# A decoder layer on Trainium2: last keys scored first and masked beside the value products, and values spread in one run

## The chip, the cores and the metric

The kernel runs on one core of a Trainium2 chip. The metric is device time in microseconds (us), from one execution to the next of the same program; the median of the runs counts, and lower is better. Engines are called by what they do: TensorE multiplies matrices, VectorE and ScalarE work elementwise and read its results (PSUM), GpSimd does elementwise work between SBUF tiles, and SyncE issues transfers.

## The reference: what is computed

A decoder layer with its normalisations behind the sums, on `x` of 32 batches x 56 tokens x 256:

```
x = layernorm(x + self_attention(x, Wq, Wk, Wv, Wo))   # 16 heads of 16, one key head, causal
x = layernorm(x + cross_attention(x, ctx, ctx))        # 16 heads of 16, 1500 keys per batch
x = layernorm(x + mixture(x, ...))                     # 8 low-rank experts, 2 chosen per token
```

The change lies in the cross attention alone. There the context (32 x 1500 x 256) is both keys and values, without a projection:

```
scores = einsum('bhqd,bhkd->bhqk', qh, kh) / sqrt(16)
causal = ki <= qi + (1500 - 56)                        # only the last 55 keys can be masked
scores = where(causal, scores, -10000.0)
out = einsum('bhqk,bhkd->bhqd', softmax(scores), vh)
```

## The kernel before

The cross attention goes through the 32 batches two at a time: a loop pass `i` takes the batches 2i (`par` 0) and 2i+1 (`par` 1). The first and the last pass are written out, the 14 between them are a hardware loop. A batch is 12 rounds (`h`, called half rounds in the code). A round takes one third of the keys (500, as four tiles of 125) and four of the 16 heads, in two pairs, each in 32 rows of TensorE. In the order `half_round` gives, the third is `h % 3`; so rounds 2, 5, 8 and 11 hold the last keys, and are called last-key rounds here.

A round on TensorE (`body` in the tensor block) is, in this order:

- **turn** (`turn_max`, line 696), in rounds 4 and 10 only: it transposes the negated row maxima that the shift of rounds 6 and 0 needs. It waits for GpSimd (`split`, lines 601 and 604), which splits each maximum into two numbers, and GpSimd waits for VectorE's `largest` (line 813).
- **maxima scores** (`maxima_scores`, line 687): two products 112 x 500, query by key, for a round nine rounds ahead, each into one of three banks in a ring. VectorE reduces each to a row maximum (`maximum`, line 802; in last-key rounds also line 804 for the masked tail). A score waits until the bank three units earlier in the ring is free (`bank_free`).
- **keys** (`keys`, line 716): eight products, four tiles of 125 keys by two pairs, into the two score banks of the round.
- **values** (`values`, line 746): 16 products of the probabilities of round h-2 with the spread values.
- **shift** (`shift`, line 732): it adds the negated maxima to all scores. In a last-key round it first waits for VectorE's `mask` (lines 819 and 823), which writes -10000 over the masked scores of the last tile (tile 3). ScalarE then takes the exponential (line 908).

VectorE takes, per round: first maximum, mask (last-key rounds), largest (rounds 3 and 9), second maximum, and in rounds 6 to 10 of the first batch the steps of the previous pass's output (reciprocal, division, sum, statistics, variance, normalising).

GpSimd (`body` in its block) works off a fixed list for each pass: the splits (four), the power that makes a standard deviation of the variance (`deviation`, line 619; the variance comes in round 8 of the first batch), the queries, and the spreading of the values (`widen`). `widen` copies the natural context `ctxN` into `ctx_ones`, where a column block of ones stands beside each head's values; it is done in six pieces, each of two instructions (lines 613 and 615). Its transfer is issued by SyncE behind the keys of the same batch, and that issue waits for the shift of round 11 (`load_natural`, line 99).

## Time and profile before

| | us |
|---|---|
| median of 3 runs | 1816.47 |
| lowest and highest run | 1812.13 and 1821.13 |
| the profiled execution, its own time | 1818.34 |
| its span, first to last instruction | 1816.5 |

| engine | busy us | share of the span |
|---|---|---|
| TensorE, products | 1415.5 | 78% |
| TensorE, weight loads (beside the products) | 1013.5 | 56% |
| VectorE | 1113.0 | 61% |
| ScalarE | 608.0 | 33% |
| GpSimd | 491.1 | 27% |

In the profile PE is TensorE, PEld its weight loads, DVE VectorE, ACT ScalarE, POOL GpSimd and SPq the queue of SyncE; PEclk is the clock that TensorE was granted, as a share of 2.4 GHz. A row of a timeline gives the start in us from the first instruction, the duration (of the merged group, from its first start to its last end), the engine, the line and the operation; in brackets the idle time before it and what ended it. One product of 32-bit numbers appears as two hardware rows, so a line's count is twice that of the code. The mean granted clock of this execution was 0.884.

### The profile page before, as it was taken

The page shows a single profiled execution, that of the slowest core. Times are in us where ns is not written, and L with a number is a line of the kernel's source. Part 1 is how long each engine was busy: PE and PEld are TensorE (multiplying, and loading weights), DVE is VectorE, ACT ScalarE, POOL GpSimd, SP SyncE. Part 2 cuts the span into 40 slices and gives each one's busy share as a digit, 9 for nine tenths or more (in the row PEclk, how much of TensorE's full clock was granted, in tenths as well). Part 3 has the DMA queues.
Part 4 walks back from the last instruction along what each step waited for, and adds up shares of the span by engine and source line. Part 5 has one row for each costly group of instructions (what it writes and reads, how often), then busy time and mean ns, then how long its engine had stood idle before and what let it go on. Part 6 is the DMA issues. An engine that isn't in the chain of part 4 may idle for free. (4 is left out here: it accounts for less than half of the span.)

```text
span 1816.5 us, 57965 instructions
## 1 busy us (share of the span) xinstructions
PE 1415.5 (78%) x23828; PEld 1013.5 (56%) x23828; DVE 1113.0 (61%) x2487; ACT 608.0 (33%) x949; POOL 491.1 (27%) x922
## 2 busy tenths in 40 slices
PE   5677588887887878788788787887767877877876
PEld 2444366676776667677677666775333534434433
DVE  1777466565565556556556555662487497586585
ACT  1233133333333333333333333333422424224221
POOL 2544222112121121211212112120044254253243
PEclk9777689898998999989899899998878988978987
DMA  7100013332322332333232233223310000000000
GB/s 211 38 0 0 1 49 109 109 99 71 122 87 95 114 93 90 97 110 99 71 122 87 95 114 93 90 79 117 93 35 1 11 0 1 11 0 0 10 1 11
DMA packets 68652, 119.77 MB, mean 66 GB/s; under 512 B 2508, under 2 KB 56908, under 8 KB 68300
## 3 DMA queue, kind: packets, MB, share of 16 engines
q1 hardware_dynamic: 68428, 116.28, 20.1%
q8 instruction: 202, 3.31, 0.8%
q14 instruction: 22, 0.18, 0.0%
HBM read 114.43 MB, written 1.84 MB: 64 GB/s over the span
## 5 line engine op out<-in xcount | busy, mean ns | idle before, releaser
L802 DVE TENSOR_REDUCE mx<-ps 112x1 f32<-112x500 f32 (+1 forms) x768 | 488.9, 653 | 416.0 <-PE ps L687 416.0
L908 ACT ACTIVATE probsT<-ps 125x896 f32<-125x896 f32 x384 | 352.2, 917 | 605.8 <-PE ps L732 602.3
L687 PE MATMUL ps<-ctxT,qbd 32*112 32x500 f32 x1536 | 491.0, 684 | 64.9 <-issue 43.6
L716 PE MATMUL ps<-qbd,ctxT 32*125 32x112 f32 x6144 | 456.1, 290 | 0.5 <-issue 0.5
L716 PEld LDWEIGHTS ps<-qbd,ctxT 32*125 32x125 f32 x6144 | 410.0, 199 | 3.2 <-issue 0.9
L732 PE MATMUL ps<-mT,sel 32*125 32x448 f32 x768 | 187.0, 483 | 77.7 <-DVE ps L823 77.3
L746 PE MATMUL ps<-probsT,ctx_ones 125*32 125x56 f32 x12288 | 242.2, 222 | 0.6 <-ACT probsT L908 0.5
L1231 PE MATMUL ps<-u_stacked,step 128*128 128x448 f32 x384 | 148.3, 476 | 83.0 <-DVE gated L1457 58.5
L746 PEld LDWEIGHTS ps<-probsT,ctx_ones 125*32 125x32 f32 x12288 | 183.0, 114 | 45.7 <-issue 8.0
L1442 DVE TENSOR_TENSOR weighted<-gated,we 128x448 f32<-128x448 f32 x192 | 205.4, 1071 | 0.5 <-PE ps L1214 0.5
L687 PEld LDWEIGHTS ps<-ctxT,qbd 32*112 32x112 f32 x1536 | 148.5, 185 | 98.1 <-issue 52.0
L1321 ACT ACTIVATE silu<-ps 128x448 f32<-128x448 f32 x192 | 103.9, 544 | 295.3 <-PE ps L1231 295.1
L1114 POOL TENSOR_TENSOR acc<-acc,weighted 128x448 f32<-128x448 f32 x144 | 165.6, 1151 | 111.3 <-DVE weighted L1442 111.3
L1231 PEld LDWEIGHTS ps<-u_stacked,step 128*128 128x128 f32 x384 | 71.2, 217 | 166.4 <-ACT silu L1321 92.6
L1457 DVE TENSOR_TENSOR gated<-silu,ps 128x448 f32<-128x448 f32 x192 | 117.6, 612 | 63.1 <-ACT silu L1321 62.0
L732 PEld LDWEIGHTS ps<-mT,sel 32*125 32x125 f32 x768 | 72.8, 186 | 118.5 <-DVE ps L823 96.7
L615 POOL COPY ctx_ones<-ctxN 125x480 f32<-125x480 f32 x192 | 111.9, 583 | 0.0
L1205 PE MATMUL ps<-x2T,w 128*128 128x448 f32 x192 | 103.5, 673 | 5.9 <-ACT silu L1321 5.2
L601 POOL TENSOR_TENSOR nm_split<-nm,unit 112x4 fp32r<-112x4 f32 x64 | 13.2, 206 | 342.5 <-DVE nm L813 342.2
L613 POOL TENSOR_TENSOR ctx_ones<-ctxN,unit 125x32 f32<-125x32 f32 x192 | 45.9, 239 | 159.9 <-DMA ctxN<-in_ctx 149.5
L619 POOL TENSOR_TENSOR rs<-va,mh 128x1 f32<-128x1 f32 x16 | 8.8, 548 | 224.5 <-DVE va L856 224.5
L1205 PEld LDWEIGHTS ps<-x2T,w 128*128 128x128 f32 x192 | 44.6, 239 | 41.8 <-issue 30.6
(143 smaller groups left out, 1340.4 us busy)
## 6 DMA issues: line engine op xcount, KB each, us to landing
ctxT<-in_ctxT SPq DMA_DIRECT2D x64, 750.0 KB, 4.5
ctxN<-in_ctx SPq DMA_DIRECT2D x32, 1500.0 KB
step_raw<-in_b13T SPq DMA_DIRECT2D x4, 768.0 KB, 5.0
acc<-in_b13T SPq DMA_DIRECT2D x4, 768.0 KB, 4.9
xT<-in_xT SPq DMA_DIRECT2D x1, 1792.0 KB, 9.3
X<-in_x SPq DMA_DIRECT2D x2, 896.0 KB
out<-ends SPq DMA_DIRECT2D x32, 56.0 KB
w<-in_w13T SPq DMA_DIRECT2D x1, 1536.0 KB, 8.4
```

Source lines behind the costliest of these rows:

```text
L615: nc.gpsimd.tensor_copy(cX[:, par, t, 1:H, 0:DH], nat[:, par, t, 1:H, :]).then_inc(s_cx, 1)
L687: nc.tensor.matmul(ps[0:PR, bank, 0:UN], qbd[rows, npar, k, :, :].rearrange("p h n -> p (h n)"), cT[rows, npar, k, u * UN:(u + 1) * UN], s ...
L716: last = nc.tensor.matmul(ps[0:KT, 2 * (h % 2) + j, t * PR:(t + 1) * PR], cT[rows, par, k, at:at + KT], qbd[rows, par, k, :, :].rearrange( ...
L732: nc.tensor.matmul(ps[0:KT, 2 * (h % 2) + j, 0:RG * PR], sel[rows, :], mT[rows, k:k + 1, :].to_broadcast([32, RG, PR]), start=False, stop= ...
L746: last = nc.tensor.matmul(ps[32 * c:32 * c + 32, O, (2 * k + rr) * T:(2 * k + rr + 1) * T], w, pT[:, h % 3, c // 2, t * PR + c % 2 * T:t * ...
L802: nc.vector.reduce_max(mx[:, p, u:u + 1], ps[0:PR, bank, 0:free], AX.X).then_inc(s_mx, 1)
L908: nc.scalar.activation(pT[:, h % 3, :, :], ps[0:KT, bank:bank + 2, 0:RG * PR], ACT.Exp).then_inc(s_ex, 1)
L1114: nc.gpsimd.tensor_tensor(acc[0:w, f, :], acc[0:w, f, :], wt[0:w, n % RING, :], ALU.add).then_inc(s_ac, 1)
L1205: nc.tensor.matmul(ps[:, hb(f) + v, 0:CT], w13[:, v, k, f * P:(f + 1) * P], xT[:, k, :, :, 0:T], start=(k == 0), stop=False, skip_group_ch ...
L1231: last = nc.tensor.matmul(ps[:, hb(f) + v, 0:CT], step13[:, v, e, f * P:(f + 1) * P], um[:, v, e, :], start=False, stop=True, skip_group_c ...
L1442: v.tensor_tensor(wt[:, n % RING, :], pg[:, n % 3, :], we[:, FE[n][1], :], ALU.mult).then_inc(s_wg, 1)
L1457: v.tensor_tensor(pg[:, n % 3, :], si[:, n % 2, :], ps[:, hb(f) + 1, 0:CT], ALU.mult).then_inc(s_pg, 1)
```

## The change

Three edits, all in the cross attention. In a last-key round TensorE now multiplies the keys of tile 3 first, then the values, then the maxima scores, and then the keys of tiles 0 to 2; these, not the shift, wait for the mask. VectorE masks ahead of its first maximum in such a round, no longer behind it. GpSimd does all six pieces of `widen` in one run ahead of the next split, where three stood ahead of it and three behind.

```diff
--- before.py
+++ after.py
@@ -619,23 +619,20 @@
                     nc.gpsimd.tensor_tensor(rs[:], va[:], mh[:], ALU.pow).then_inc(s_pw, 1)
 
                 def body(i, first, last):
-                    first_half, second_half = range(PIECES // 2), range(PIECES // 2, PIECES)
                     split(i, 1)
                     if not first:
                         deviation(i - 1)
                         pool.wait_ge(s_pv, i * 2 * HR)
-                    widen(i, 1, first_half)
+                    widen(i, 1, range(PIECES))
                     split(i, 2)
-                    widen(i, 1, second_half)
                     if not last:
                         pool.wait_ge(s_ma, i * 4 * HR + 2 * HR)
                         queries(i * 2 + 2, 0)
                     split(i, 3)
                     if not last:
                         pool.wait_ge(s_pv, i * 2 * HR + HR)
-                        widen(i + 1, 0, first_half)
+                        widen(i + 1, 0, range(PIECES))
                         split(i, 4)
-                        widen(i + 1, 0, second_half)
                         pool.wait_ge(s_ma, i * 4 * HR + 4 * HR)
                         queries(i * 2 + 3, 1)
 
@@ -703,21 +700,25 @@
                                                    aT[:, slot, :, :].rearrange("p b n -> p (b n)"), C("ident"))
                     last.then_inc(s_at, 1)
 
-                def keys(i, par, h):
+                def keys(i, par, h, tiles):
 
                     k, rr, g = half_round(h)
-                    if not (isinstance(i, int) and i == 0 and par == 0 and h < 2):
+                    last_first = g == NU - 1
+                    if last_first and 0 in tiles:
+
+                        pe.wait_ge(s_tm, i * 8 + par * 4 + h // NU + 1)
+                    elif not (isinstance(i, int) and i == 0 and par == 0 and h < 2):
 
                         pe.wait_ge(s_ex, i * 2 * HR + par * HR + h - 1)
-                    for t in range(4):
+                    for t in tiles:
                         for j in range(PG):
                             rows = slice(32 * (PG * rr + j), 32 * (PG * rr + j) + 32)
                             at = (g * 4 + t) * KT
                             last = nc.tensor.matmul(
                                 ps[0:KT, 2 * (h % 2) + j, t * PR:(t + 1) * PR], cT[rows, par, k, at:at + KT],
-                                qbd[rows, par, k, :, :].rearrange("p h n -> p (h n)"), start=(t == 0), stop=False,
+                                qbd[rows, par, k, :, :].rearrange("p h n -> p (h n)"), start=(t == (3 if last_first else 0)), stop=False,
                                 skip_group_check=True)
-                            if g == NU - 1 and t == 3:
+                            if last_first and t == 3:
                                 last.then_inc(s_st, 1)
 
                 def shift(i, par, h):
@@ -725,8 +726,6 @@
                     k, rr, g = half_round(h)
                     if g == 0 and rr == 0:
                         pe.wait_ge(s_mT, i * 4 + par * 2 + k + 1)
-                    if g == NU - 1:
-                        pe.wait_ge(s_tm, i * 8 + par * 4 + h // NU + 1)
                     for j in range(PG):
                         rows = slice(32 * (PG * rr + j), 32 * (PG * rr + j) + 32)
                         nc.tensor.matmul(ps[0:KT, 2 * (h % 2) + j, 0:RG * PR], sel[rows, :],
@@ -749,24 +748,32 @@
                                 start=(g == 0 and t == 0), stop=(g == NU - 1 and t == 3), skip_group_check=True)
                     last.then_inc(s_pv, 1)
 
+                def attend(i, par, h, first):
+                    if h >= 2:
+                        values(i, par, h - 2)
+                    elif not (first and par == 0):
+                        values(i - 1 + par, 1 - par, HR + h - 2)
+
                 def body(i, first, last_body):
                     for par in range(2):
                         for h in range(HR):
+                            if par == 0 and h == 0 and first:
+                                pe.wait_ge(s_sel, 2)
                             if h in MU and not (last_body and par == 1 and h == MU[1]):
                                 turn_max(i, par, h, first)
                             if (par, h) == (0, FIN) and not first:
                                 finish(i - 1, bank_free(i, (0, FIN, "f")))
+                            if h % NU == NU - 1:
+                                keys(i, par, h, (3,))
+                                attend(i, par, h, first)
                             if not (last_body and par == 1 and h >= LEAD):
                                 for j in range(PG):
                                     maxima_scores(i, par, h, j, first)
-                            if par == 0 and h == 0:
-                                if first:
-                                    pe.wait_ge(s_sel, 2)
-                            keys(i, par, h)
-                            if h >= 2:
-                                values(i, par, h - 2)
-                            elif not (first and par == 0):
-                                values(i - 1 + par, 1 - par, HR + h - 2)
+                            if h % NU == NU - 1:
+                                keys(i, par, h, (0, 1, 2))
+                            else:
+                                keys(i, par, h, (0, 1, 2, 3))
+                                attend(i, par, h, first)
                             shift(i, par, h)
 
                 pe.wait_ge(s_one, 3)
@@ -873,11 +880,11 @@
                         for h in range(HR):
                             scored = not (last_body and par == 1 and h >= LEAD)
                             for j in range(PG):
+                                if j == 0 and h % NU == NU - 1:
+                                    mask(i, par, h)
                                 if scored:
                                     maximum(i, par, h, j)
                                 if j == 0:
-                                    if h % NU == NU - 1:
-                                        mask(i, par, h)
                                     if h == LEAD:
                                         largest(i, 2 * par + 1)
                                     if h == LEAD + HR // 2 and not (last_body and par == 1):
```

TensorE, in the loop, first batch: the last-key round 2, up to the wait for the mask. `ctxT,qbd` are maxima scores, `qbd,ctxT` keys, `probsT,ctx_ones` values and `mT,sel` the shift. Before:

```order
L673 REGISTER_ALU
L687 MATMUL ps<-ctxT,qbd 112x500 [waits unit_max]
L673 REGISTER_ALU
L687 MATMUL ps<-ctxT,qbd 112x500 [waits unit_max]
L711 REGISTER_ALU
L716 MATMUL ps<-qbd,ctxT 125x112 [waits exp_ready]
L716 MATMUL ps<-qbd,ctxT 125x112 x7
L740 ISA
L746 MATMUL ps<-probsT,ctx_ones 32x56 [waits aT_ready,ctx_widened]
L746 MATMUL ps<-probsT,ctx_ones 32x56 x15
L729 ISA
L732 MATMUL ps<-mT,sel 125x448 [waits last_keys_masked]
```

and after:

```order
L717 MATMUL ps<-qbd,ctxT 125x112 [waits exp_ready]
L717 MATMUL ps<-qbd,ctxT 125x112
L739 ISA
L745 MATMUL ps<-probsT,ctx_ones 32x56 [waits aT_ready,ctx_widened]
L745 MATMUL ps<-probsT,ctx_ones 32x56 x15
L670 REGISTER_ALU
L684 MATMUL ps<-ctxT,qbd 112x500 [waits unit_max]
L670 REGISTER_ALU
L684 MATMUL ps<-ctxT,qbd 112x500 [waits unit_max]
L709 ISA
L717 MATMUL ps<-qbd,ctxT 125x112 [waits last_keys_masked]
L717 MATMUL ps<-qbd,ctxT 125x112 x5
```

Two of the eight keys products have moved to the front, the values come before the maxima scores, and the wait for the mask (`last_keys_masked`) has moved from the shift to the third of the keys products.

GpSimd, in the loop, first batch: `rs` is the power of the variance, `ctx_ones` the pieces of the spreading and `nm_split` the split that the turn of round 10 waits for. Before:

```order
L619 TENSOR_TENSOR rs<-va,mh 128x1 [waits va2_ready]
L626 ISA
L609 ISA [waits attended]
L613 TENSOR_TENSOR ctx_ones<-ctxN,unit 125x2x16 [waits cN1_loaded]
L615 COPY ctx_ones<-ctxN 125x2x15x16
L613 TENSOR_TENSOR ctx_ones<-ctxN,unit 125x2x16
L615 COPY ctx_ones<-ctxN 125x2x15x16
L613 TENSOR_TENSOR ctx_ones<-ctxN,unit 125x2x16
L615 COPY ctx_ones<-ctxN 125x2x15x16
L597 REGISTER_ALU
L601 TENSOR_TENSOR nm_split<-nm,unit 112x4 [waits m_turned,nm_ready]
L604 TENSOR_TENSOR nm_split<-nm,nm_split 112x4 [waits nm_high]
```

and after, from the fourth piece on (the three ahead of it stand behind `rs` as before):

```order
L613 TENSOR_TENSOR ctx_ones<-ctxN,unit 125x2x16
L615 COPY ctx_ones<-ctxN 125x2x15x16
L613 TENSOR_TENSOR ctx_ones<-ctxN,unit 125x2x16
L615 COPY ctx_ones<-ctxN 125x2x15x16
L613 TENSOR_TENSOR ctx_ones<-ctxN,unit 125x2x16
L615 COPY ctx_ones<-ctxN 125x2x15x16
L597 REGISTER_ALU
L601 TENSOR_TENSOR nm_split<-nm,unit 112x4 [waits m_turned,nm_ready]
L604 TENSOR_TENSOR nm_split<-nm,nm_split 112x4 [waits nm_high]
```

The split has moved behind the fourth, fifth and sixth piece. In the second batch of the pass the same has happened, without an `rs` ahead of the pieces.

## Rows read from the trace of the kernel before

**Rows 1.** Busy us (and instructions) of the engines in a stretch, granted clock, DMA share

```profile
215.00:1260.00 1045.00, 860.02 (x20864) 715.91 (x20864) 605.93 (x1715) 375.54 (x480) 196.12 (x590) 0.92 0.29 92
```

**Rows 2.** Waits: engine line waited for: us in total, times, longest us

```profile
POOL ctx_ones L613 <- DMA ctxN<-in_ctx: 149.5, 14, 11.8
...
PE ps L732 <- DVE ps L823: 77.3, 124, 0.7
```

**Rows 3.** TensorE's timeline: start us, us, line, operation, count [idle before]

```profile
619.60 0.47 PE L732 MATMUL ps<-mT,sel 32*125 32x448 f32 x2
...
619.90 0.48 PE L716 MATMUL ps<-qbd,ctxT 32*125 32x112 f32 x6
...
620.21 0.71 PE L716 MATMUL ps<-qbd,ctxT 32*125 32x112 f32 x10
620.85 0.60 PE L746 MATMUL ps<-probsT,ctx_ones 125*32 125x56 f32 x32
622.13 0.47 PE L732 MATMUL ps<-mT,sel 32*125 32x448 f32 x2 [0.67 <-DVE ps L823]
622.43 0.77 PE L687 MATMUL ps<-ctxT,qbd 32*112 32x500 f32 x2
622.65 0.47 PE L716 MATMUL ps<-qbd,ctxT 32*125 32x112 f32 x4
...
623.71 0.60 PE L746 MATMUL ps<-probsT,ctx_ones 125*32 125x56 f32 x32
624.24 0.46 PE L732 MATMUL ps<-mT,sel 32*125 32x448 f32 x2
```

**Rows 4.** VectorE's timeline in the same round

```profile
620.82 0.62 DVE L802 TENSOR_REDUCE mx<-ps 112x1 f32<-112x445 f32 x1 [0.60 <-PE ps L687]
...
621.52 0.06 DVE L819 MEMSET seen<- 128x1 f32 x1
...
621.98 0.61 DVE L802 TENSOR_REDUCE mx<-ps 112x1 f32<-112x445 f32 x1
...
624.14 0.17 DVE L813 TENSOR_REDUCE nm<-mx 112x4 f32<-112x20 f32 x1
```

**Rows 5.** GpSimd's timeline, first batch of a pass, rounds 8 to 10

```profile
638.55 0.55 POOL L619 TENSOR_TENSOR rs<-va,mh 128x1 f32<-128x1 f32 x1 [13.59 <-DVE va L856]
639.06 0.24 POOL L613 TENSOR_TENSOR ctx_ones<-ctxN,unit 125x32 f32<-125x32 f32 x1
...
640.70 0.58 POOL L615 COPY ctx_ones<-ctxN 125x480 f32<-125x480 f32 x1
641.24 0.20 POOL L601 TENSOR_TENSOR nm_split<-nm,unit 112x4 fp32r<-112x4 f32 x1
```

**Rows 6.** TensorE's timeline: last shift, turn, last-key shift; the second batch's turn

```profile
639.62 0.47 PE L732 MATMUL ps<-mT,sel 32*125 32x448 f32 x2
641.78 0.31 PE L696 MATMUL ps<-cst,nm_split 112*128 112x112 f32 x1 [1.69 <-POOL nm_split L604]
...
647.85 0.47 PE L732 MATMUL ps<-mT,sel 32*125 32x448 f32 x2 [0.70 <-DVE ps L823]
...
670.36 0.32 PE L696 MATMUL ps<-cst,nm_split 112*128 112x112 f32 x1 [0.24 <-POOL nm_split L604]
```

**Rows 7.** GpSimd's timeline, second batch of the pass

```profile
667.47 0.24 POOL L613 TENSOR_TENSOR ctx_ones<-ctxN,unit 125x32 f32<-125x32 f32 x1 [10.58 <-DMA ctxN<-in_ctx]
...
669.81 0.21 POOL L601 TENSOR_TENSOR nm_split<-nm,unit 112x4 fp32r<-112x4 f32 x1
```

**Rows 8.** SyncE's timeline: the issue of the natural context

```profile
649.04 0.29 SPq L99 DMA_DIRECT2D ctxN<-in_ctx  x1
```

**Rows 9.** Windows: first batch's turn to shift, second batch's, and after the stall

```profile
641.78:647.85 6.07, 5.37 (x107) 4.62 (x107) 2.86 (x9) 1.18 (x2) 2.11 (x6) 0.72 0.01 3
605.67:610.16 4.49, 3.85 (x107) 3.30 (x107) 2.54 (x8) 1.89 (x3) 2.11 (x6) 1.00 0.01 4
...
642.70:646.10 3.40, 3.40 (x63) 3.01 (x58) 1.59 (x3) 0.56 (x1) 1.19 (x3) 0.50 0.02 5
```

## Prediction

> **What bounds the kernel now.** I read first the busy time of one stage. The cross attention, which the change touches, lasts from about 215 to 1260 us [rows 1]: TensorE is busy 860 of 1045 us, VectorE 606, GpSimd 196. TensorE is the engine to follow there, and only what delays it costs time. Next I read who waited for whom [rows 2]: TensorE stood 77.3 us in front of the shift (line 732), in 124 of 128 last-key rounds, until VectorE had masked the last key tile, and GpSimd stood 149.5 us for the natural context. The first is what the change attacks. The second tells that, in half of the batches, the spreading of the values starts when a transfer lands.
>
> Then the timelines. In a last-key round at full clock [rows 3] one shift starts at 619.60 and the next at 622.13, 2.53 us later, with 0.67 us of it idle; the next round takes 624.24 - 622.13 = 2.11. VectorE [rows 4] starts the first reduction 1.22 us after the score product began (619.60 to 620.82), is free for the mask 0.70 later (621.52), and the shift starts 0.61 after that.
>
> Last, the queue of GpSimd. In the first batch of a loop pass [rows 5] it gets the variance (power at 638.55), spreads three pieces from 639.06 on, and only then splits the maximum, at 641.24. TensorE, whose last shift began at 639.62, stands 1.69 us for it before the turn at 641.78 [rows 6]. In the second batch [rows 7] the data lands at 667.47, three pieces follow, the split comes at 669.81, and TensorE turns at 670.36, after 0.24 us of waiting [rows 6].
>
> **The change part by part: the spreading (six pieces ahead of the split).** A piece is two instructions; from 639.06 to the split at 641.24 three pieces take 2.18 us, 0.73 each, and three more cost 2.18. What hides them? In the first batch nothing: the split already follows directly on the third piece and TensorE already waits. So the turn comes 2.18 us later, 15 times (the passes that have a variance to wait for). In the second batch the third piece ends just before 669.81, and TensorE waits 0.24; the slack is about nil, so another 2.18, 15 times. An earlier arrival could hide it, but the transfer is issued at 649.04 [rows 8], after the shift at 647.85 [rows 6], and lands 18.4 us later; the change moves neither. Behind the waiting turn stand, in TensorE's order, all scores, keys and values of the round, so ScalarE and VectorE stop too. What moves forward (no pieces behind the split) was never waited for, and gains nothing. Bounds for one stall: 0 and 2.18; I take 2.18. (The title's "half batch without a split" is the stretch between two splits; the second of them is still there, and now stands behind all six pieces.)
>
> **The last-key round.** It goes through by hand, from the start of the shift before it. The two products of tile 3 start at 0.30 (619.60 to 619.90 in rows 3) and 0.41 (products come in pairs; ten hardware rows from 620.21 take 0.71 with 0.27 each, a pitch of 0.11). Values follow 0.2 after the last product, at 0.61, take 0.39 and hand over in 0.14: the two maxima scores start at 1.13. Tile 3 ends at 0.68; with 0.13 until VectorE starts and its 0.61, the other six products may go at 1.41, and their last starts at 1.96: shift at 2.15. That is 0.38 sooner than 2.53. But this is not the end of it. The maxima scores start 1.13 later than before, and the next round's second score needs the bank that the first of them fills (three banks in a ring). Its reduction starts at 1.13 + 1.22 = 2.35, its tail ends 0.70 later, and the score can't start before about 3.16, where 2.56 would do. The keys stand behind it in order. From the first key product to the next shift it is 1.59 (622.65 to 624.24), so that shift comes at 3.16 + 0.1 + 1.59 = 4.85, against 4.64 before: the 0.38 are given back, and 0.2 more. Where the next round makes a new maximum, its reduction counts: it ended at 624.14, that is 4.54 before; now it ends at about 4.5, and the turn comes at the same time.
>
> So of eight last-key rounds in a loop pass, five gain nothing (0 within 0.2 each, some 0.15 together in our favour) or lie beside the transfer. Two keep their 0.38, since what follows is the issue of the transfer or the start of the loop: -0.76. The eighth (round 8 of the first batch) feeds the variance, which VectorE now reaches about 0.5 later (its second reduction starts near 3.1 instead of 2.38; the extra final steps there already took part of that): +0.5, bounds 0 and 0.7.
>
> **The clock.** The turn after the 1.69 us stall is followed by 3.4 us at a granted clock of 0.50, its lower level of 1.2 GHz, and from this turn to the shift of round 11 it takes 6.07 us, where the same two rounds take 4.49 at full clock [rows 9]: 1.58 us lost. The new stall of the second batch is 2.18 + 0.24 = 2.4 us, longer than the one that costs this today. I take 1.58 for it, 15 times (bounds 0 and 1.58); for the longer stall of the first batch, whose loss is already there, 0.4 more (bounds 0 and 1.58). The Trainium skill, TensorE: Matmul & The Clock Gate, section on what is actually happening, says that idleness, not load, halves the array's clock, and that activity gives it back; it speaks against this change. Without such a rule the clock term would be nil. The trace agrees with it at this place, by the 0.50 behind the 1.69 us of idle.
>
> **The sum.** One loop pass: 2.18 + 2.18 + 0.5 - 0.76 - 0.15 = +3.95 us, times 15 = +59. Clock: 15 x 1.58 = 24, and 15 x 0.4 = 6. Together +89 us on the profiled execution's 1818.3 (span 1816.5): 1907. The median of the runs shown lies 1.9 below the profiled time, so I predict 1905.
>
> **The rivals.**
> 1. The clock doesn't fall behind the new stall. For: the idle of 0.67 in each last-key round never cost any. Against: the same place in the first batch. 1816 + 59 = 1875.
> 2. The lower clock lasts longer, through the next rounds as well: another 1.58 in each pass, +24: 1929. For: at the loop start, behind a longer idle, it lasts about twice as long.
> 3. Faster: the mask's wait goes, and the split isn't late. Place: the shift of the last-key rounds; price: 0.38 x 128 = 49 us, 1767. It decides if GpSimd has spread all six pieces before the maximum is there, 2.2 us sooner than rows 5 and 7 let it. Only other timing of variance and transfer would do that, and the change offers none.
> 4. The ring stall doesn't come, the split's does: five more rounds of a pass keep up to 0.6 each, 3.0 x 15 = 45 us, and the clock stays: 1816 + 59 - 45 = 1830.
> 5. The two cancel (the split late in one half only, the gain kept in most rounds): about 1816.
>
> **How the numbers follow.** Forecast 49%, rival 1 25%, rival 2 13%, rival 3 4%, rival 4 5%, rival 5 4%. The time is that of the likeliest, 1905. The range reaches from 12 below rival 1 to just above rival 2, 1862 to 1932; left out are rivals 3 to 5 and the ends, some 18%. Faster by over 0.5% (9 us, about what a measurement of this kernel can tell from no change) is rival 3, 0.04; within it rival 5, 0.04; slower the rest, 0.92.
>
> **What would show it.** Right: the split of rounds 9 to 10 starts after six pieces in both batches; TensorE waits for it about 4.4 us in the first batch and 2.4 us in the second, in all about 100 us for GpSimd where single rows showed 1.69 and 0.24; the wait for the mask falls from 77 us to a few; the wait of a maxima score for VectorE's reduction appears in the round after; the granted clock is 0.50 behind the turn of the second batch too. Wrong: a split that starts before 2 us after the third piece; a second batch whose transfer lands 2 us sooner after its issue; a time under 1840.

## The result, and the profile after

The changed kernel takes 1966.57 us (median of 4 runs, 1940.99 to 1976.99), the kernel before 1817.33 (4 runs): slower, with a ratio of 1.0735, 95% interval 1.0634 to 1.0837. The ratio leaves out runs more than 1.5% above the fastest of their kernel, here 1972.89 (the profiled one) and 1976.99, so by the ratio the change costs 134 us, and each difference below that is taken from the changed kernel's median would be some 16 us smaller. The direction is the one forecast; the size is not: +149 us by the medians, where +88 was predicted and the range ended at 1932.

The profiled execution took 1972.89 us. The page of the changed kernel (span, busy time, and the granted clock in 40 slices):

```profile
span 1971.1 us, 57966 instructions
## 1 busy us (share of the span) xinstructions
PE 1627.6 (83%) x23828; PEld 1139.9 (58%) x23828; DVE 1116.8 (57%) x2487; ACT 608.0 (31%) x949; POOL 492.4 (25%) x922
...
PEclk9878687988978878988867967977587898988987
```

The busy time of TensorE's products rose from 1415.5 to 1627.6 us without one more instruction. The cross attention alone, from its first shift to its last (busy time of TensorE, its weight loads, VectorE, ScalarE and GpSimd; clock; DMA share; GB/s), is the first row here. The second and third are the stretch behind one turn of round 10, and what follows it:

```profile
236.30:1403.50 1167.20, 1051.24 (x20742) 832.14 (x20739) 593.88 (x1673) 374.06 (x477) 190.07 (x573) 0.82 0.25 82
...
613.20:626.70 13.50, 13.13 (x181) 10.80 (x183) 4.97 (x13) 3.02 (x4) 0.94 (x4) 0.50 0.23 75
626.70:630.00 3.30, 3.30 (x97) 2.82 (x92) 1.96 (x5) 1.28 (x2) 0.00 (x0) 1.00 0.34 121
```

The stage takes 1167.2 us, against 1010.5 from first to last shift before, so it holds the whole difference. Its mean clock is 0.82, against 0.93 before ([rows 1] give 0.92 for a slightly wider stretch). As the clock has two levels, about 2 x (1 - 0.82) x 1167 = 420 us of it ran at half clock, where 2 x (1 - 0.93) x 1010 = 141 us did before (the clock's own records add up to 426 and 145). Taken as work at half speed, these 280 us more are at most 140 us of time, by estimate. After the turn at 613.57 the clock stays at 0.50 for 13.5 us; in [rows 9] it was 3.4.

Who waited for whom in the changed kernel (us in total, times, longest), the rows that answer to [rows 2]:

```profile
PEld ps L684 <- DVE mx L811: 92.3, 133, 2.5
...
POOL ctx_ones L613 <- DMA ctxN<-in_ctx: 81.1, 15, 10.0
...
PE ps L693 <- POOL nm_split L604: 63.7, 18, 4.3
```

The wait of the shift for the mask, 77.3 us before, is gone from the list. A wait of the maxima scores' weight loads for VectorE (the ring's bank) has come, 92.3 us in 133 cases; weight loads run ahead of their products, and the products themselves stood idle for it 8.5 us in 24 cases. GpSimd's wait for the natural context fell from 149.5 to 81.1 us. In the second batch it now has another wait behind the pieces: they are done by 642.8, and the split waits for VectorE's maximum:

```profile
646.05 0.21 POOL L601 TENSOR_TENSOR nm_split<-nm,unit 112x4 fp32r<-112x4 f32 x1 [3.22 <-DVE nm L820]
```

So there TensorE and VectorE are behind GpSimd, and the split doesn't hold them up.

GpSimd in the first batch, from its timeline, answering to [rows 5]:

```profile
608.16 0.55 POOL L619 TENSOR_TENSOR rs<-va,mh 128x1 f32<-128x1 f32 x1 [14.03 <-DVE va L863]
608.68 0.24 POOL L613 TENSOR_TENSOR ctx_ones<-ctxN,unit 125x32 f32<-125x32 f32 x1
...
612.49 0.58 POOL L615 COPY ctx_ones<-ctxN 125x480 f32<-125x480 f32 x1
613.03 0.21 POOL L601 TENSOR_TENSOR nm_split<-nm,unit 112x4 fp32r<-112x4 f32 x1
```

TensorE's turn behind it, answering to [rows 6]:

```profile
613.57 0.45 PE L693 MATMUL ps<-cst,nm_split 112*128 112x112 f32 x1 [4.08 <-POOL nm_split L604]
```

The split stands behind six pieces, 4.35 us after the first, and TensorE waits 4.08 us for it. Over 15 passes this gap is 4.09 us on the mean, 61.4 in all; it was 1.71.

TensorE's timeline through a last-key round and the next at full clock, answering to [rows 3]:

```profile
634.68 0.47 PE L731 MATMUL ps<-mT,sel 32*125 32x448 f32 x2
634.98 0.37 PE L717 MATMUL ps<-qbd,ctxT 32*125 32x112 f32 x4
635.28 0.60 PE L745 MATMUL ps<-probsT,ctx_ones 125*32 125x56 f32 x32
635.81 0.68 PE L684 MATMUL ps<-ctxT,qbd 32*112 32x500 f32 x2
636.05 0.47 PE L717 MATMUL ps<-qbd,ctxT 32*125 32x112 f32 x4
...
636.72 0.45 PE L731 MATMUL ps<-mT,sel 32*125 32x448 f32 x2
637.01 1.61 PE L684 MATMUL ps<-ctxT,qbd 32*112 32x500 f32 x3
638.04 0.68 PE L717 MATMUL ps<-qbd,ctxT 32*125 32x112 f32 x7
...
639.10 0.60 PE L745 MATMUL ps<-probsT,ctx_ones 125*32 125x56 f32 x32
639.63 0.47 PE L731 MATMUL ps<-mT,sel 32*125 32x448 f32 x2
```

From shift to shift the last-key round takes 636.72 - 634.68 = 2.04 us (2.53 before) and the next 639.63 - 636.72 = 2.91 (2.11 before). The merged row at 637.01 is the first maxima score and the start of the second one, which must wait for its bank; the keys start only at 638.04.

### The profile page after: what moved, and what is told of

It is laid out like the page before. It is cut to its first block and busy times, and to the rows that moved or that the text cites. A ratio compares the mean times of both kernels' runs of the same rounds, so it can differ in the third digit from the quotient of the medians.

```text
span 1971.1 us, 57966 instructions
## 1 busy us (share of the span) xinstructions
PE 1627.6 (83%) x23828; PEld 1139.9 (58%) x23828; DVE 1116.8 (57%) x2487; ACT 608.0 (31%) x949; POOL 492.4 (25%) x922
## 5 line engine op out<-in xcount | busy, mean ns | idle before, releaser
L684 PE MATMUL ps<-ctxT,qbd 32*112 32x500 f32 x1536 | 627.6, 767 | 53.2 <-issue 34.1
L717 PE MATMUL ps<-qbd,ctxT 32*125 32x112 f32 x6144 | 545.8, 320 | 0.0
L717 PEld LDWEIGHTS ps<-qbd,ctxT 32*125 32x125 f32 x6144 | 486.5, 225 | 12.3 <-DVE ps L830 6.6
L745 PE MATMUL ps<-probsT,ctx_ones 125*32 125x56 f32 x12288 | 271.9, 239 | 8.7 <-issue 8.5
L684 PEld LDWEIGHTS ps<-ctxT,qbd 32*112 32x112 f32 x1536 | 175.9, 206 | 176.6 <-DVE mx L811 92.3
L745 PEld LDWEIGHTS ps<-probsT,ctx_ones 125*32 125x32 f32 x12288 | 207.4, 125 | 60.6 <-issue 30.2
L731 PE MATMUL ps<-mT,sel 32*125 32x448 f32 x768 | 203.7, 526 | 0.0
L693 PE MATMUL ps<-cst,nm_split 112*128 112x112 f32 x64 | 22.9, 358 | 63.7 <-POOL nm_split L604 63.7
L591 POOL TENSOR_TENSOR qbd<-X1T,cst 128x112 f32<-128x112 f32 x64 | 22.4, 372 | 195.9 <-PE ps L731 195.8
L830 DVE COPY_PREDICATED_SCALAR ps<-cst,fill 61x224 f32 x128 | 58.8, 460 | 18.7 <-issue 16.6
## 6 DMA issues: line engine op xcount, KB each, us to landing
w<-in_w13T SPq DMA_DIRECT2D x1, 1536.0 KB, 10.2
```

The lines of the kernel that those rows point to most:

```text
L684: nc.tensor.matmul(ps[0:PR, bank, 0:UN], qbd[rows, npar, k, :, :].rearrange("p h n -> p (h n)"), cT[rows, npar, k, u * UN:(u + 1) * UN], s ...
L717: last = nc.tensor.matmul(ps[0:KT, 2 * (h % 2) + j, t * PR:(t + 1) * PR], cT[rows, par, k, at:at + KT], qbd[rows, par, k, :, :].rearrange( ...
L731: nc.tensor.matmul(ps[0:KT, 2 * (h % 2) + j, 0:RG * PR], sel[rows, :], mT[rows, k:k + 1, :].to_broadcast([32, RG, PR]), start=False, stop= ...
L745: last = nc.tensor.matmul(ps[32 * c:32 * c + 32, O, (2 * k + rr) * T:(2 * k + rr + 1) * T], w, pT[:, h % 3, c // 2, t * PR + c % 2 * T:t * ...
```

## The experiments

Each kernel was timed in rounds beside the kernel before. Medians are in us, the ratio with its 95% interval; "half clock" is worked out as above from the stage's row. In the table, "behind the split" means this edit of GpSimd's list, against the kernel before:

```diff
-                    widen(i, 1, first_half)
                     split(i, 2)
-                    widen(i, 1, second_half)
+                    widen(i, 1, range(PIECES))
...
-                        widen(i + 1, 0, first_half)
                         split(i, 4)
-                        widen(i + 1, 0, second_half)
+                        widen(i + 1, 0, range(PIECES))
```

| kernel | TensorE | VectorE's mask | six pieces | median | ratio | cross attention | its clock |
|---|---|---|---|---|---|---|---|
| before | old | behind | 3 + 3 | 1816 to 1820 | | 1010.5 | 0.93 |
| changed | new | ahead | ahead of the split | 1966.57 | 1.0735 | 1167.2 | 0.82 |
| mask_alone | new | ahead | 3 + 3 | 1922.80 | 1.0617 [1.0562, 1.0672] | 1117.1 | 0.83 |
| widen_alone | old | behind | ahead of the split | 1903.71 | 1.0493 [1.0439, 1.0547] | 1103.1 | 0.89 |
| widen_dve | old | ahead | ahead of the split | 1889.87 | 1.0404 [1.0362, 1.0445] | 1081.6 | 0.88 |
| dve_only | old | ahead | 3 + 3 | 1799.57 | 0.9898 [0.9864, 0.9932] | 994.5 | 0.93 |
| after_warm | new, filled | ahead | ahead of the split | 1854.29 | 1.0192 [1.0155, 1.0228] | 1051.6 | 0.94 |
| before_warm | old, filled | behind | 3 + 3 | 1788.65 | 0.9844 [0.9814, 0.9874] | 984.8 | 0.96 |
| after_ring | new, score later | ahead | ahead of the split | 1971.72 | 1.0840 [1.0776, 1.0903] | 1170.9 | 0.81 |
| after_maxfirst | new, scores first | ahead | ahead of the split | 1881.43 | 1.0359 [1.0320, 1.0397] | 1078.9 | 0.87 |
| mask_late_widen | new | ahead | behind the split | 1847.72 | 1.0193 [1.0135, 1.0251] | 1035.4 | 0.89 |
| ring_late_widen | new, score later | ahead | behind the split | 1822.61 | 1.0036 [1.0011, 1.0061] | 1013.1 | 0.93 |
| late_widen | old | behind | behind the split | 1766.28 | 0.9723 [0.9702, 0.9743] | 958.6 | 0.96 |
| dve_late_widen | old | ahead | behind the split | 1745.53 | 0.9601 [0.9572, 0.9630] | 944.5 | 0.95 |

**The two parts apart.** mask_alone has the edits of TensorE and VectorE and the old list of GpSimd; widen_alone the new list and the old order elsewhere. The theory that was taken into these runs: idle time ahead of the turn sets off the stretch at half clock, and the new order costs next to nothing.

> TensorE and VectorE as in the changed kernel, GpSimd's list as before (three pieces on either side of the split). Theory A (the idle ahead of the turn of round 10 sets off the long stretch at half clock, and the new order of the last-key rounds by itself costs next to nothing): that idle stays near 2.2 us, the clock is 0.50 for some 3.4 us behind it, and the time is 1800 to 1835 us. Rival B (the new order on TensorE keeps the clock low once it has fallen, whatever the idle): the stretch at 0.50 stays over 10 us in each pass and the time is 1860 to 1920 us.

> GpSimd spreads all six pieces ahead of the next split, TensorE and VectorE as before. Theory A: TensorE is idle 3.9 us ahead of the turn of round 10 in the first batch, the clock then stays at 0.50 for over 10 us, and nearly the whole loss of the change shows: 1900 to 1945 us. Rival B: the idle costs 2.2 us twice and one short stretch of low clock, 1850 to 1885 us.

mask_alone took 1922.80 us, +106 on the kernel before: theory A fell. Rival B named the mechanism, with a time just under the measured one (1860 to 1920) and over 10 us at half clock in each pass, where 12 of 15 passes have it. The turn of round 10 waits hardly longer than before, but the clock behaves otherwise. The turn in mask_alone's timeline:

```profile
671.50 0.31 PE L696 MATMUL ps<-cst,nm_split 112*128 112x112 f32 x1 [1.91 <-POOL nm_split L604]
```

The stage of mask_alone (columns as in the stretches above):

```profile
237.30:1354.40 1117.10, 1036.67 (x20742) 819.39 (x20739) 593.46 (x1674) 373.81 (x477) 189.70 (x573) 0.83 0.26 85
```

Half clock: about 2 x 0.17 x 1117 = 380 us (370 by the clock's records, 225 more than before), after a wait of 1.91 us (mean 1.92) where the kernel before had 1.71.

widen_alone took 1903.71 us, +87. Its stage:

```profile
238.10:1341.20 1103.10, 875.15 (x20744) 737.54 (x20739) 589.14 (x1673) 375.58 (x477) 189.63 (x573) 0.89 0.27 86
```

Its waits for the split, all together (us in total, times, longest):

```profile
PE ps L693 <- POOL nm_split L604: 100.6, 58, 4.2
```

The 100.6 us are 3.89 us in each of 15 first batches (58.4) and 2.33 in 15 second ones (34.9), and small ones. Here both stalls that the prediction priced are there. Behind the long one the clock was low for 6.8 us in 14 of 15 passes, where theory A wanted over 10. So the time lies in theory A's range (1900 to 1945) and above rival B's (1850 to 1885), while the length of the stretch speaks against A: neither holds as it was put. Each part by itself costs more than half of the whole, and they don't add: 106 + 87 = 193, and together they cost 149.

**Is it idleness that lowers the clock?** Two kernels fill the wait ahead of the turn of round 10 in the first batch with work that nobody reads, nine products in after_warm (shown) and four in before_warm:

```diff
+                            if par == 0 and h == MU[1] and not first:
+                                for _ in range(9):
+                                    nc.tensor.matmul(ps[:, O, 256:512], C("ident"), cst[:, 0:256],
+                                                     start=False, stop=False, skip_group_check=True)
                             if h in MU and not (last_body and par == 1 and h == MU[1]):
```

> The changed kernel with nine products of 128x128 by 256 columns, whose result nobody reads, ahead of the turn of round 10 in the first batch of each pass but the first; they need about 3.9 us at full clock and fit into the 4.6 us in which TensorE waits for GpSimd there. Theory A (idleness lowers the clock): no stretch at 0.50 behind this turn, rounds 10 to 13 run about 4 us faster in each pass, of which the wait for the split in the second batch takes 2 back: 1880 to 1930 us. Rival B (the clock falls for the order or the load, not for the idle): 1950 to 1985 us, as the changed kernel or slower.

> The kernel before with four products of 128x128 by 256 columns, whose result nobody reads, ahead of the turn of round 10 in the first batch of each pass but the first: 1.7 us of work in a wait of 1.69 us. Idleness as the cause of the low clock: no stretch at 0.50 behind this turn, 1.6 us less in each of 15 passes, 1790 to 1800 us. If not: 1816 to 1825.

after_warm took 1854.29 us, 112 less than the changed kernel, and faster than either theory expected. The fill and the turn behind it in TensorE's timeline, in one pass:

```profile
589.89 4.15 PE L764 MATMUL ps<-cst 128*128 128x256 f32 x18
594.05 0.31 PE L693 MATMUL ps<-cst,nm_split 112*128 112x112 f32 x1
```

The whole stage of after_warm:

```profile
240.70:1292.30 1051.60, 1004.37 (x21012) 792.54 (x21009) 589.55 (x1673) 374.69 (x477) 189.48 (x573) 0.94 0.28 91
```

The added work runs 4.15 us where TensorE stood idle for 4.09, the turn comes no earlier, and yet the stage is 116 us shorter. Behind none of the 15 turns did the clock fall. before_warm took 1788.65 us, 29 less than the kernel before, a little more gain than the 1790 to 1800 expected. So at this place the idle time is the trigger, and what it costs behind itself is 29 us in the old order (15 x 1.9) and 112 in the new. The fill is full-array work (128 x 128), and the products of the rounds around it use 32 rows or 32 columns; no run fills the wait with the kernel's own kind, so it is not shown that any work at all would do. The Trainium skill, TensorE: Matmul & The Clock Gate, the section on what is actually happening, has activity as what releases the throttle; these two runs agree with it.

**The same parts without the long waits.** With all six pieces behind the split, no turn waits long for GpSimd.

> The kernel before, but GpSimd spreads all six pieces behind the split of round 9 in both batches, none ahead of it. Both theories: the idle ahead of the turn of round 10 falls from 1.69 to about 0.3 us, the values are spread long before they are needed, and the low clock behind it goes: 15 x (1.4 + 1.6) = 45 us less, about 1772 us. If the spreading behind the split is late for the values of the next batch, it is slower than that; 1817 would mean that the stall was hidden anyway.

> The new order on TensorE and VectorE, with all six pieces of the spreading behind the split, so that no turn waits for GpSimd for more than about 0.3 us. Theory C (two causes: an idle stretch makes the clock fall, and the new order keeps it low for 10 to 35 us where the old one kept it low for 3 to 7): without the idle the clock falls only at the start of each pass, and the time is 1770 to 1800 us, the 0.3 us per last-key round on top of the 1766 us of the old order. Theory D (the new order makes the clock fall by itself, in rounds without any long wait): 1830 to 1900 us.

> As mask_late_widen, but in the round behind a last-key round the second maxima score, which waits for a bank of the ring, stands behind keys and values instead of ahead of them. If that wait is what gives the last-key round's gain back, the pair of rounds takes 4.4 us at full clock instead of 5.0 (4.65 in the old order): 1740 to 1770 us. If the bank is not what the round waits for, the time is that of mask_late_widen.

> TensorE's order as before, all six pieces behind the split, and only VectorE's mask ahead of its first maximum in a last-key round. By the walk through the rows the last-key round takes 2.0 us instead of 2.5 and the next one 2.5 instead of 2.1: the same sum within 0.1, 1755 to 1775 us. If the mask's place behind the maximum was the whole of the wait, 1730; if later maxima stall TensorE more, 1785.

late_widen took 1766.28 us (1772 expected), so the spreading behind the split is in time. On this footing the new order still costs 81 us: mask_late_widen took 1847.72, in the range of theory D (the clock falls by the order itself, 1830 to 1900) and not of C (it falls only behind an idle stretch, and then stays low for longer, 1770 to 1800). Yet the trace shows C's mechanism, behind an idle stretch that nobody had foreseen. First its stage, and then four successive stretches of 3.4 us in the second batch of a pass:

```profile
237.80:1273.20 1035.40, 975.80 (x20740) 765.77 (x20737) 591.56 (x1673) 372.34 (x477) 193.29 (x573) 0.89 0.28 92
665.70:669.10 3.40, 3.40 (x81) 2.74 (x84) 2.36 (x9) 1.39 (x2) 0.00 (x0) 1.00 0.86 216
669.10:672.50 3.40, 1.43 (x55) 1.08 (x53) 1.54 (x4) 1.07 (x2) 0.00 (x0) 1.00 0.36 107
672.50:675.90 3.40, 3.40 (x39) 2.37 (x38) 0.78 (x4) 0.60 (x1) 0.00 (x0) 0.54 0.02 5
675.90:679.30 3.40, 3.40 (x53) 2.89 (x52) 2.17 (x8) 0.31 (x1) 1.71 (x6) 0.50 0.00 0
```

In the second of the four TensorE is busy for 1.43 us of 3.4, and from the third on the clock is half. What it waited for is in its timeline:

```profile
672.47 0.56 PE L745 MATMUL ps<-probsT,ctx_ones 125*32 125x56 f32 x19 [1.97 <-issue]
```

In the middle of the values of round 8 of the second batch TensorE stands 1.97 us for "issue", which is time in which the profile shows nothing that it waited for. In this execution 14 passes have such a gap there, 25.6 us in all; the stretch ahead of this one has the DMA at a share of 0.86. The old order has one such place in a pass, at its start (43.6 us in 13 cases). Behind 12 of the 14 the clock is half for 10 to 20 us, and these stretches are 215 of the stage's 230 us at half clock. Counted from shift to shift, rounds 8 to 11 of the second batch take 15.5 us (mean of 13 passes), against 9.7 in late_widen. That is 5.8 us a pass, or 81 in 14, and so the whole loss. From round 2 of the first batch to round 7 of the second, where both kernels run almost wholly at full clock, the new order is 0.7 us a pass longer (43.2 us against 42.5), and the first two rounds of a pass are 0.9 shorter.

What ends the gap can be read from the DMA records. The page of mask_late_widen has a queue that carries instructions (packets, MB, share):

```profile
q8 instruction: 202, 3.31, 0.7%
```

One of these packets runs from 670.04 to 671.16, and TensorE goes on at 672.47. In each of the 14 gaps such a packet lands 1.3 to 1.5 us before the end, though a pass has only about 12 of them. The gaps at the start of a pass end 1.5 to 1.7 us behind one, all 13 of the kernel before and all 13 of mask_late_widen. (These last are shorter, 26.1 us, and the profile puts only 8.1 of it down to "issue", the rest to a maximum.) So both kinds go with the arrival of instructions. Why the packet comes late just there in the new order is not shown. The changed kernel has the gap in round 8 too, 8.5 us in 8 cases, and two of them begin a stretch of 20.5 us at half clock.

The new ring order moves the second maxima score of the round behind a last-key round:

```diff
-                                for j in range(PG):
+                                for j in range(1 if h % NU == 0 else PG):
                                     maxima_scores(i, par, h, j, first)
...
                                 attend(i, par, h, first)
+                            if scored and h % NU == 0:
+                                maxima_scores(i, par, h, 1, first)
```

The waits for the ring's bank in mask_late_widen:

```profile
PEld ps L684 <- DVE mx L811: 96.5, 138, 2.5
```

And in ring_late_widen, where the line is one lower:

```profile
PEld ps L684 <- DVE mx L812: 23.9, 65, 2.4
```

ring_late_widen took 1822.61 us, 25 less than mask_late_widen, and still 56 more than late_widen: 1740 to 1770 was expected, and that was a miss. Nor can the 25 us be put down to the ring's wait. The gap in round 8 is gone in this kernel, and rounds 8 to 11 of the second batch take 9.4 us instead of 15.5; the rest of a pass is 4 us longer. A new gap is part of that, 1.10 us in round 7 of the first batch (15 times, 16.5 us), where a score waits for the division.

dve_late_widen took 1745.53 us, 9 below the 1755 to 1775 expected, a miss on the good side. It shifts after 2.03 and 2.44 us, 4.47 for the pair of rounds, where the expectation had the sum unchanged at 4.64 to within 0.1. It is the fastest kernel of the study, 4.0% below the kernel before. Its whole edit is GpSimd's list above and this in VectorE's block:

```diff
+                                if j == 0 and h % NU == NU - 1:
+                                    mask(i, par, h)
                                 if scored:
                                     maximum(i, par, h, j)
                                 if j == 0:
-                                    if h % NU == NU - 1:
-                                        mask(i, par, h)
```

> The kernel before with VectorE's edit alone: the mask ahead of the first maximum in a last-key round, TensorE and GpSimd as before. Against late_widen the same edit gave 21 us. It should give about as much here if it is independent of the spreading: 1790 to 1802 us; 1817 if the gain depends on the turn not waiting.

Alone, on the kernel before, that edit gave 1799.57 us, 20 less than the kernel before in the same rounds. So the gain hardly hangs on the spreading: it is 21 with all six pieces behind the split, and 14 with all six ahead (widen_dve against widen_alone).

**What in the new order keeps the clock low?** after_ring is the changed kernel with the ring edit; after_maxfirst has the maxima scores of a last-key round back ahead of the values; widen_dve has TensorE's old order and both other edits.

```diff
                             if h % NU == NU - 1:
                                 keys(i, par, h, (3,))
-                                attend(i, par, h, first)
                             if not (last_body and par == 1 and h >= LEAD):
                                 for j in range(PG):
                                     maxima_scores(i, par, h, j, first)
                             if h % NU == NU - 1:
+                                attend(i, par, h, first)
                                 keys(i, par, h, (0, 1, 2))
```

> The changed kernel, GpSimd's list included, with the second maxima score of the round behind a last-key round placed behind keys and values. The turn of round 10 still waits about 4 us for GpSimd. If it is the wait for the ring's bank, in the rounds that follow, that keeps the clock low once it has fallen, the stretch at 0.50 behind the turn is 7 us instead of 14, and the time is 1880 to 1910 us. If the wait costs only its own 0.3 us per pair, the stretch stays at 14 us and the time is 1940 to 1955.

> The changed kernel, but in a last-key round the two maxima scores stand ahead of the values, beside the keys of tile 3, instead of behind them; the wait for the mask and GpSimd's list stay as changed. If it is the place of the maxima scores that keeps the clock low (in the changed order they lie beside six keys products and the shift alone), the stretch at 0.50 behind the turn of round 10 shrinks from 14 to 7 us and the time is 1890 to 1915 us. If it is the splitting of the keys into two bursts, the stretch stays at 14 us or more, and the time is 1940 to 1980.

> TensorE's old order with the other two edits of the change, VectorE's and GpSimd's. The turn of round 10 waits about 4 us, as in the changed kernel. If TensorE's order is what keeps the clock low, the stretch at 0.50 behind it is 7 us and the time is widen_alone's less some 20, 1875 to 1895 us. If VectorE's edit has a part in it, over 1920.

The stage of after_ring:

```profile
236.70:1407.60 1170.90, 1035.14 (x20746) 803.46 (x20740) 601.11 (x1674) 375.46 (x477) 189.43 (x573) 0.81 0.25 81
```

The stage of after_maxfirst:

```profile
239.00:1317.90 1078.90, 926.17 (x20744) 711.89 (x20739) 588.70 (x1673) 375.05 (x477) 189.66 (x573) 0.87 0.27 88
```

The stage of widen_dve:

```profile
238.50:1320.10 1081.60, 921.45 (x20744) 756.75 (x20739) 582.64 (x1673) 375.11 (x477) 189.47 (x573) 0.88 0.27 88
```

after_ring took 1971.72 us, as long as the changed kernel, with 0.81 as its clock, and outside both ranges that were expected (1880 to 1910, 1940 to 1955). The stretch behind the long wait fell from 13.7 to 10.2 us, but the turn of the second batch now waits about 1 us again and has 20.5 us at half clock behind it in most passes. So taking the ring's wait away does not bring the clock back; as the edit brings gaps of its own, it is no clean test of that wait. The long wait for the split is the same in all three, 4.09 to 4.12 us on the mean. after_maxfirst took 1881.43, 85 less than the changed kernel, by moving two products in one round of three; widen_dve 1889.87, as expected. after_maxfirst lies just below the 1890 to 1915 of the theory that it speaks for. So what costs some 80 us on this list of GpSimd is the place of the maxima scores behind the values in the last-key rounds. With them ahead of the values, and the keys still in two bursts, the time is that of the old order. The stretch behind the turn varied in after_maxfirst (3.4 to 13.7 us), so the 7 us that was expected of it is not what the records show; the clock of the stage, 0.87 against 0.82, and the time are.

## Why the prediction was right and wrong, by its steps

- **Six pieces ahead of the split, first batch.** Right. The sum has 1.69 + 2.18 = 3.87 us for this stall; 3.89 was found in widen_alone and 4.09 in the changed kernel, 15 times. (The 4.4 among the signs does not follow from the sum.) The variance is about as late as said.
- **The same in the second batch.** Right as a mechanism, hidden in the changed kernel. widen_alone shows it: 2.33 us (2.4 forecast), 15 times. In the changed kernel only one such gap of over 0.9 us is left: the rounds at half clock ahead of it make TensorE so late that GpSimd waits for the maximum instead (3.22 us in the pass shown). The wait for GpSimd is 63.7 us in all, where the signs had about 100. The +2.18 of the sum was not on the path; the rounds at half clock were.
- **The walk through the last-key round.** Right to about 0.1 us at full clock: shift to shift 2.04 (2.15 forecast), the scores at 1.13 behind the shift (635.81 - 634.68; 1.13 forecast), the next shift after 4.95 in all (4.85 forecast, 4.64 before). The gain of 0.49 is handed back by the ring's bank, with 0.3 on top. The sum did not follow the walk: 4.85 against 4.64 is 0.2 lost in each of five rounds, 15 us in all, and the sum has 0.15 us gained a pass. That hardly shows, by luck: in mask_late_widen the pairs are 0.3 to 0.5 us longer at full clock, but rounds 4 and 7 of the first batch are 0.4 and 0.8 shorter.
- **The clock. This step failed.** It took 1.58 us for one new stall and 0.4 for the longer one, 30 us in all, from [rows 9]. These rows tell how long the clock stays low behind a stall of 1.69 us in TensorE's *old* order. The change alters both the stall and the order behind it. The half-clock time of the stage went from about 141 to 420 us. These 280 us more are up to 140 us of time, where 30 were taken. Behind the turn the stretch went from 3.4 us to 13.7 (the middle of 15), with up to 37. Filling the stall gave back 112 us in the new order and 29 in the old.
- **What the prediction took the TensorE edit to cost, hardly anything.** mask_alone puts it, with VectorE's, at +106 on the old list and mask_late_widen at +81 on the late one. VectorE's part of it is a gain of 20, so TensorE's order by itself costs 102 to 126 us on these two lists, and 77 on the list of the change (1966.57 against widen_dve's 1889.87). Little of that is there at full clock (0.7 us a pass in mask_late_widen); it comes in the rounds behind an idle stretch. GpSimd's part was forecast at 15 x (2.18 + 2.18) + 30 = 95 us, and widen_alone measured 87. The two stalls are right in it, but the agreement of the sum is partly luck: the half-clock time grew by 104 us (145 to 249 by the clock's records), up to 52 us of time where 30 were taken, and what gave the difference back was not traced.
- **Rivals.** Rival 2, the clock low for longer, pointed the right way and was given 13% and 24 us; it is this with several times the price. Rivals 1 and 3 to 5 fell. The range held the terms at the bounds of single rows, but no bound for an order whose behaviour at half clock no row of before shows. It should have had one: a stage that goes to half clock altogether.

Open are two things. Why TensorE stays at half clock for longer when the maxima scores lie beside six keys products and the shift, instead of beside the eight keys products, is not shown; after_maxfirst shows that it is their place and not the two bursts of keys, and the ring's wait is not cleanly excluded. And why an instruction packet comes late in round 8 of the second batch was not tried.

## What to carry to other kernels

Place a short step that everybody waits for ahead of bulk work in an engine's list: moving the spreading behind the split took 50 us off, and moving one mask ahead of one reduction another 20. A stall of TensorE must be priced with the stretch at half clock behind it, and that stretch belongs to the order of the work that follows; where a change touches both, rows of the old order are no bound. A wait that vanishes is worth only what is left of it over the next round too, here less than nothing. And where a new order brings a loss, the gaps that the profile names "issue" belong to what is compared: here one gap and the half clock behind it were 81 us.

## What the runs showed of the hardware

- Work that nobody needs can pay: nine products of 128 x 128 by 256, 4.15 us of pure fill in each of 15 passes, made the changed kernel 112 us faster; behind none of the 15 turns was there a stretch at half clock.
- The same set of products, with two of them in another place of every third round, took 1881 or 1967 us; the mean granted clock of the stage was 0.87 or 0.82.
- TensorE can be shown busy for nearly all of a stretch and be at half clock: 13.13 of 13.50 us behind the turn. The share of busy time rose with the change (836 of 1010 us, then 1051 of 1167) while the kernel became slower.
- TensorE stands idle for its instructions inside a loop pass, and where it does moves with their order: 43.6 us at the pass's start before, and in mask_late_widen 26.1 there and 25.6 in round 8 of the second batch. Each of these 40 gaps ends 1.3 to 1.7 us behind the landing of a packet of the instruction queue. That TensorE waits for that packet is read from this distance; no run changed it.
